# First q and k products by thirds, two weight slices loaded on ScalarE's queue, the values' weights split earlier and on GpSimd

### What does this kernel compute?

```python
# layer 0, per graph (512 nodes, width 384, 12 heads of 32); layer 1 is alike, with a mask and other scales
q = (x @ Wq.T).reshape(b, n, 12, 32)
k = (x @ Wk.T).reshape(b, n, 12, 32)
v = (x @ Wv.T + bv).reshape(b, n, 12, 32)
scores = jnp.einsum('bqhd,bkhd->bhqk', q, k) * 384 ** -0.5 + (adj + adj)[:, None]
p = jax.nn.softmax(scores, axis=-1)                # rows of zeros only are handled apart
out = jnp.einsum('bhqk,bkhd->bqhd', p, v).reshape(b, n, 384)
x = _layernorm(x + out @ Wo.T + bo)
```

### What was edited?

Wq's and Wk's first slices are loaded from ScalarE's queue. Wv is loaded ahead of the second rows of adj; its low part is made by GpSimd, ahead of the splits of the rest of Wq and Wk. The q and k products for the first scores run third by third, all three kinds of product for a third as soon as it is there. Dummy products of the identity stand between the thirds (7 and 3) and around the first scores (7 before, 8 behind). The counts in the waits for GpSimd's splits rise by one; ScalarE enters the first unit after Wv's low part, and waits for the rest of Wk ahead of its first copy to oT instead, where that part of Wk lay.

```diff
                 if i > SECOND_PIECES:
-                    sp.wait_ge(w_pool_out.sem, i - FIRST_PIECES)
+                    sp.wait_ge(w_pool_out.sem, i - FIRST_PIECES + 1)
                 load_weight(i)
 ...
                 if starting:
-                    sp.wait_ge(w_pool_out.sem, 1)
+                    sp.wait_ge(w_pool_out.sem, 2)
                     sp.wait_ge(first_lo_out.sem, 1)
 ...
                 if starting:
-                    sp.wait_ge(w_pool_out.sem, 3)
+                    sp.wait_ge(w_pool_out.sem, 4)
                     load_xin(1)
 ...
                     if switching:
-                        sp.wait_ge(w_pool_out.sem, 6)
+                        sp.wait_ge(w_pool_out.sem, 7)
                         load_adj(nxt, 0)
 ...
                 sp.dma_start(xT_raw[:, t], x_turned[0, P * t:P * t + P]).then_inc(xT_loaded[t].sem, DMA)
-                if t != 1:
-                    load_weight(t // 2)
             sp.dma_start(adj_raw[:, 0, :], nodes(adj, first)[:, 0, :]).then_inc(first_rows_loaded.sem, DMA)
+            load_weight(2)
             sp.dma_start(adj_raw[:, 1, :], nodes(adj, first)[:, 1, :]).then_inc(raw_loaded.sem, DMA)
-            for i in (2, 3, 4):
+            for i in (3, 4):
                 load_weight(i)
 ...
                 pool.wait_ge(w_pool_hi.sem, n + 1)
+                pool.tensor_tensor(lo, landed, hi.bitcast(F32), ALU.subtract).then_inc(w_pool_out.sem, 1)
+
+            def low_part_of_first_values():
+
+                hi, lo, landed = parts_of(2)
+                pool.wait_ge(first_hi_out.sem, 3)
                 pool.tensor_tensor(lo, landed, hi.bitcast(F32), ALU.subtract).then_inc(w_pool_out.sem, 1)
 ...
                 make_bias(Unit(0, 0), c)
+            low_part_of_first_values()
             split_weight(3)
 ...
-            def first_query_product(ps_job):
-
-                pe.wait_ge(first_hi_out.sem, 1)
-                for t in range(G):
+            def first_products(m, ps_job, thirds):
+
+                for t in thirds:
                     pe.wait_ge(xT_first_hi.sem, t + 1)
-                    pe.matmul(ps_job, w_hi[:, 0, t, 0:P], xT_hi[:, t, :], start=(t == 0), stop=False)
-                    if t < G - 1:
-                        warm_up(5)
-                pe.wait_ge(first_lo_out.sem, 1)
-                for t in range(G):
-                    pe.matmul(ps_job, w_lo[:, 0, t, 0:P], xT_hi[:, t, :], start=False, stop=False)
-                for t in range(G):
+                    pe.wait_ge(first_hi_out.sem, m + 1)
+                    pe.matmul(ps_job, w_hi[:, m, t, 0:P], xT_hi[:, t, :], start=(t == 0), stop=False)
+                    pe.wait_ge(first_lo_out.sem, m + 1)
+                    pe.matmul(ps_job, w_lo[:, m, t, 0:P], xT_hi[:, t, :], start=False, stop=False)
                     pe.wait_ge(job_out["x"].sem, t + 1)
-                    mm = pe.matmul(ps_job, w_hi[:, 0, t, 0:P], xT_lo[:, t, :], start=False, stop=(t == G - 1))
+                    mm = pe.matmul(ps_job, w_hi[:, m, t, 0:P], xT_lo[:, t, :], start=False, stop=(t == G - 1))
                 return mm
+
+            def first_queries_and_keys():
+
+                q_ps, k_ps = seat("q", Unit(0, 0), 0), seat("k", Unit(0, 0), 0)
+                first_products(0, q_ps, (0,))
+                warm_up(7)
+                first_products(0, q_ps, (1,))
+                warm_up(3)
+                first_products(1, k_ps, (0, 1))
+                first_products(0, q_ps, (2,)).then_inc(job_ready["q"].sem, 1)
+                first_products(1, k_ps, (2,)).then_inc(job_ready["k"].sem, 1)
 ...
                     m = "qk".index(kind)
-                    if kind == "q" and i == unit.layer == unit.graph == 0:
-                        mm = first_query_product(ps_job)
+                    if unit.layer:
+                        pe.wait_ge(job_hi["x"].sem, job_hi["x"].at(unit, C))
                     else:
-                        if unit.layer:
-                            pe.wait_ge(job_hi["x"].sem, job_hi["x"].at(unit, C))
-                        else:
-                            pe.wait_ge(job_out["x"].sem, job_out["x"].at(unit, G))
-                        if unit.layer or i:
-                            pe.wait_ge(w_pool_out.sem, 5 + m if unit.layer else 1 + m)
-                        else:
-                            pe.wait_ge(first_lo_out.sem, 1 + m)
-                        mm = products(ps_job, [cols(t, m, (P * i, P * i + P)) for t in w],
-                                      [cols(t, (0, N)) for t in xT], part, of, late=1,
-                                      wait_for_low=low_part_of_x(unit, C) if unit.layer else None)
+                        pe.wait_ge(job_out["x"].sem, job_out["x"].at(unit, G))
+                    if unit.layer or i:
+                        pe.wait_ge(w_pool_out.sem, 6 + m if unit.layer else 2 + m)
+                    mm = products(ps_job, [cols(t, m, (P * i, P * i + P)) for t in w],
+                                  [cols(t, (0, N)) for t in xT], part, of, late=1,
+                                  wait_for_low=low_part_of_x(unit, C) if unit.layer else None)
                 elif kind == "v":
                     if i == 0 and part == 0:
-                        weights_split, count = (w_pool_out, 4) if unit.layer else (first_lo_out, 3)
-                        pe.wait_ge(weights_split.sem, count)
+                        pe.wait_ge(w_pool_out.sem, 5 if unit.layer else 1)
                     mm = products(ps_job[:, 0:D], [cols(t, (P * i, P * i + P)) for t in xT],
 ...
                     if i == 0:
-                        pe.wait_ge(w_pool_out.sem, 3)
+                        pe.wait_ge(w_pool_out.sem, 4)
                         pe.wait_ge(att_hi_out.sem, att_hi_out.at(unit, G))
 ...
                     pe.matmul(ps_s[:, n % GH, 0:P], ident[:], ident[:], start=True, stop=True)
+
+            def fill(times):
+
+                for _ in range(times):
+                    pe.matmul(seat("v", Unit(0, 0), 0)[:, 0:P], ident[:], ident[:], start=True, stop=True)
 ...
             warm_up(12)
-            for step in first_steps():
-                if step == 0:
-                    score(Unit(0, 0), 0)
-                elif not isinstance(step, int):
-                    for part in range(PARTS[step[0]]):
-                        side_job(*step, part)
+            first_queries_and_keys()
+            fill(7)
+            score(Unit(0, 0), 0)
+            fill(8)
             units(unit)
 ...
         def _(act):
+            def load_weight(i):
+
+                source, _, columns, landed = pieces[i]
+                act.dma_start(landed[:, :, columns], features(source)[:, :, columns]).then_inc(w_loaded[i].sem, DMA)
+
             def split_weight(i):
 ...
                     act.wait_ge(att_lo_out.sem, att_lo_out.at(before, g + 1))
+                elif g == 0:
+                    act.wait_ge(w_pool_out.sem, 3)
                 act.activation(oT[:, g, :], seat("o", unit, g), ACT.Copy).then_inc(o_out.sem, 2)
 ...
+            for i in range(2):
+                load_weight(i)
             for t in range(G):
                 act.activation(xT_hi[:, t, :], xT_raw[:, t, :], ACT.Copy).then_inc(xT_first_hi.sem, 1)
-                if t != 1:
-                    split_weight(t // 2)
+                if t < 2:
+                    split_weight(t)
             for step in first_steps():
 ...
                     job(*step)
-            act.wait_ge(first_lo_out.sem, 3)
-            act.wait_ge(w_pool_out.sem, 2)
+            act.wait_ge(first_lo_out.sem, 2)
+            act.wait_ge(w_pool_out.sem, 1)
             units(unit)
 ...
                                   ALU.subtract).then_inc(job_out["x"].sem, 1)
-                if t != 1:
-                    split_weight(t // 2)
+                if t < 2:
+                    split_weight(t)
             for step in first_steps():
                     maxima(Unit(0, 0), step)
-                    if step == 3:
-                        split_weight(2)
                 else:
```

### Where does the old version spend its time?

One profiled execution on the slowest core, in us unless ns is written; L12 is line 12 of the kernel. 1 busy time (PEld: TensorE's weight loads), 2 busy tenths in 40 slices (PEclk: granted clock), 3 DMA queues, 4 the chain that ended last, 5 costly groups with the idle time before them and its releaser, 6 DMA issues.

```text
span 288.7 us, 6452 instructions; the slowest of 8 cores (286.1 to 288.7 us)
## 1 busy us (share of the span) xinstructions
PE 268.1 (93%) x2180; PEld 179.5 (62%) x2180; DVE 226.9 (79%) x589; ACT 227.6 (79%) x557; POOL 113.7 (39%) x105
## 2 busy tenths in 40 slices
PE   7879999999999989899999998999999998989980
PEld 7649575587666568467657655867756655445660
DVE  1293788877479899587689889996698999989983
ACT  3443999998699896577888999678789799987732
POOL 1492871811129750859537513222209001021032
PEclk9977999999999999979999999999999999999997
DMA  6984189678058186068227709307525708457302
GB/s 175 277 131 164 38 236 202 138 166 200 2 128 200 50 205 169 14 164 201 75 73 172 194 13 207 76 1 167 126 76 129 161 3 191 103 130 164 111 2 110
DMA packets 18689, 37.14 MB, mean 129 GB/s; under 512 B 4320, under 2 KB 10208, under 8 KB 18656
## 3 DMA queue, kind: packets, MB, share of 16 engines
q1 hardware_dynamic: 18656, 36.72, 52.3%
HBM read 12.06 MB, written 1.57 MB: 47 GB/s over the span
## 4 chain that ended last, share of the span: by engine, by line
PE 66%; DVE 8%; SPq 7%; ACT 6%; DMA 4%; issue 4%; POOL 2%; ACTq 0%; DVEq 0%
PE ps_work L720 28%; PE ps_s L839 13%; PE ps_work L847 11%; SPq L485 7%; PE ps_work L866 5%; PE ps_work L878 5%; ACT minus_s L981 4%; DVE minus_s L1081 3%; DMA turned_probs<-in_x_turned_dram 2%; DMA raw<-in_L_gnn_Wq_dram 2%; DVE swapped L1100 1%; ACT turned_probs L995 1%; PE ps_work L895 1%; PE ps_work L754 1%; POOL w_lo L555 1%
## 5 line engine op out<-in xcount | busy, mean ns | idle before, releaser
L981 ACT ACTIVATE minus_s<-minus_s,minus_max 128x512 f32<-128x512 f32 x192 | 137.5, 718 | 20.2 <-DVE minus_max L1081 19.6
L1081 DVE CUSTOM_DVE_ANT_0 minus_s<-ps_s,bias 128x512 f32<-128x512 f32 x192 | 122.8, 683 | 37.6 <-PE ps_s L839 31.8
L847 PEld LDWEIGHTS ps_work<-ident,minus_s 128*128 128x128 f32 x416 | 46.7, 140 | 29.4 <-issue 19.7
L847 PE MATMUL ps_work<-ident,minus_s 128*128 128x128 f32 x416 | 61.7, 278 | 3.4 <-ACT minus_s L981 1.2
L839 PE MATMUL ps_s<-k_sb,q_sb 32*128 32x512 f32 x384 | 61.0, 649 | 2.3 <-DVE minus_max L1081 1.5
L995 ACT ACTIVATE turned_probs<-ps_work 128x512 f32<-128x512 f32 x91 | 53.6, 589 | 12.0 <-PE ps_work L847 11.3
L1100 DVE STREAM_TRANSPOSE swapped<-minus_s 128x512 f32<-128x512 f32 x88 | 57.2, 685 | 6.9 <-ACT minus_s L981 6.9
L981 ACT ACTIVATION_READ_ACCUMULATOR minus_s<-minus_s,minus_max 128x1 f32 x192 | 37.2, 194 | 0.0
L839 PEld LDWEIGHTS ps_s<-k_sb,q_sb 32*128 32x128 f32 x384 | 17.3, 183 | 16.6 <-issue 9.2
L582 POOL TENSOR_SCALAR bias<-raw 128x512 f32<-128x512 f32 x8 | 15.5, 1932 | 28.3 <-DMA raw<-in_adj_dram 17.6
L878 PE MATMUL ps_work<-moved_probs,v_sb 128*32 128x256 f32 x352 | 21.3, 382 | 0.6 <-DMA moved_probs<-swapped 0.5
(11 more groups left out here) (100 smaller groups left out, 347.4 us busy)
## 6 DMA issues: line engine op xcount, KB each, us to landing
moved_probs<-swapped SPq DMA_DIRECT2D x176, 128.0 KB, 2.4
raw<-in_adj_dram SPq DMA_DIRECT2D x7, 512.0 KB, 4.1
x_rows<-in_x_dram SPq DMA_DIRECT2D x2, 768.0 KB, 10.0
out_dram<-x_rows SPq DMA_DIRECT2D x8, 192.0 KB, 1.9
turned_probs<-in_x_turned_dram SPq DMA_DIRECT2D x3, 256.0 KB, 5.4
scratch<-in_x_turned_dram SPq DMA_DIRECT2D x1, 768.0 KB, 6.0
turned_probs<-in_L_gnn_Wv_dram SPq DMA_DIRECT2D x1, 576.0 KB, 8.0
x_rows<-in_L_gnn_Wo_dram SPq DMA_DIRECT2D x1, 576.0 KB, 10.9
```

Of the source, the lines that this page charges most:

```text
L847: mm = pe.transpose(to[:, P * kc:P * kc + P], probs[:, t // GH % HELD, t % GH, P * kc:P * kc + P], ident[:])
L981: act.activation(probs[:, t // GH % HELD, t % GH, :], minus_s[:, t // GH % HELD, t % GH, :], ACT.Exp, bias=minus_max[at], scale=-1.0, accu ...
L1081: dve.tensor_tensor_reduce(minus_s[:, t // GH % HELD, t % GH, :], ps_s[:, t % GH, :], bias[:, 2 * half + c, :], -1.0, BIG, ALU.add, ALU.mi ...
```

### What were the times without the change?

| what | value |
|---|---|
| time, median of 3 runs | 292.1 us (291.96 to 292.62) |
| the profiled execution's own time | 290.51 us |
| its span, slowest core (core 6) | 288.7 us (all cores 286.1 to 288.7) |
| PE busy | 268.1 us (93%) |
| DVE busy | 226.9 us (79%) |
| ACT busy | 227.6 us (79%) |
| POOL busy | 113.7 us (39%) |
| mean granted TensorE clock, core 6 | 0.975 |

### What was predicted before the run?

TensorE, busy for 93% of the span, was taken to set the end. Value products' start 3.1 + clock 1.7 - GpSimd's later work 0.5 = 4.3 us faster, giving 287.8 us, range 285.8 to 290.6 us.

### Did it help?

The kernel now needs 0.71% less time.

| what | before | changed |
|---|---|---|
| time, median of 13 runs | 291.54 us | 288.98 us |
| ratio to before, with its 95% interval | 1 | 0.9929 (0.9907 to 0.9952) |
| the profiled execution's own time | 290.51 us | 288.78 us |
| its span, slowest core | 288.7 us (core 6) | 287.0 us (core 4) |
| PE / DVE / ACT / POOL busy | 268.1 / 226.9 / 227.6 / 113.7 us | 269.6 / 225.1 / 227.6 / 115.5 us |

A forecast was written before the change was run, and what follows sets the result against it.

The forecast's parts named there:

- The value products were to start 3.1 us earlier: First unit: the 36 value products were put at 16.8 us instead of 19.95 us, a gain of 3.1 us.
- Wv's low part was to be ready near 16.5 us: On GpSimd, behind two bias blocks: started near 13 us, taking 3 to 4 us, Wv's low part ends near 16.5 us.
- The first scores were to start 1.7 us earlier: By thirds, most products between 9.34 and 13.12 us move ahead of the last third; first scores start about 1.7 us earlier.
- The dummies were to lie in waits and cost nothing: On TensorE: the dummy products lie in waits and cost nothing on the path.
- The clock was counted at 1.7 us of at most 2.5 us: Value products: no idle time before them and dummies in gaps may keep the clock up; 1.7 us counted of up to 2.5.
- 0.5 us were to be given back by GpSimd's later work: GpSimd's other splits and bias blocks come 2 to 3 us later, may hold back the third wave of scores; costs 0.5 us.
- Later units were not to absorb the gain: Units after the start: no reason to absorb the 4.3 us, as their waits are on each other.
- The way to the other side: Two-queue loads bring x's last third or adj's second half some 4 us late: 293.2 us; chance of slower 0.07.

### Why the forecast had the right direction but twice the size

**The main cause.** The forecast was 287.8 us with a range of 285.8 to 290.6 us, 4.3 us faster than the 292.1 us then known; the measured 288.98 us lies in the range, with half of the gain. The change made the kernel faster because the 36 first value products run at the full TensorE clock. Their granted clock was 0.50 on every core at 20 to 22 us before and is 1.00 after, and the 36 products take 6.57 us instead of 9.01 us on the slowest cores. This was shown in both directions. The kernel before with 15 dummies added around its first eight scores, and nothing else changed, kept the clock and took 0.9935 of its time (0.9899 to 0.9971), where the whole change takes 0.9929 (0.9907 to 0.9952). The changed kernel without its 15 dummies around the first scores lost the clock and took 1.0012 (0.9978 to 1.0046). What TensorE did ahead of the fall was to wait for VectorE's maxima between single scores, 7 matmul records in 2 us; on five of the eight cores it then waited for Wv's low part as well.

The Trainium skill, page "TensorE: Matmul & The Clock Gate", section "HAM oscillation — how this bites in real kernels", tells of a kernel whose TensorE waits for loads between bursts of matmuls and is gated back to half its clock each time. The traces agree that waits between matmuls cost half the clock, with 0.50 where they stood bare and 1.00 where dummies filled them; but here they were short waits between single scores, and one longer wait of 1.90 us by itself left the clock at 1.00.

**The value products were to start 3.1 us earlier.** This step failed, and it is the one that halved the gain. They start 0.3 us earlier by the median of the cores (19.80 against 20.08 us), and 0.2 us later on the slowest core. The 3.1 us were counted from the low part's end alone. TensorE's own order was left out: the second four scores stand ahead of the products, and on the slowest core before they ended only 0.87 us ahead of them, so 1.7 us earlier scores allow 2.6 us at most. The two halves of the step fared differently.

- Wv's low part was to be ready near 16.5 us. It is ready at 17.76 us by the median, 2.1 us earlier than before, as GpSimd starts on it at 15.1 us, not at 13 us: the high part on ScalarE comes only behind k's copy. The length, taken as 3 to 4 us, was 2.64 us. It is no longer what the products wait for. With it put back on VectorE the products started 1.1 us later and the ratio was 0.9954 (0.9908 to 1.0000), so the move is worth about 1.1 us of third-wave start, in a kernel that has the dummies.
- The first scores were to start 1.7 us earlier. They start 0.6 us later (14.85 against 14.28 us).

**The dummies were to lie in waits and cost nothing.** This step failed too, and it is why the first scores came late. TensorE works in a fixed order, so a dummy costs nothing only where the next real instruction could not have started. There are 25 new dummies: 7 and 3 between the thirds, 7 ahead of the first scores and 8 behind them. On the slowest core the first 7 stand ahead of the second third, whose high part of x was ready before they began; the 3 stand ahead of the k products, which start 0.9 us after Wk's low part is out; and the 7 ahead of the first scores hold these back 0.7 us behind k's copy. Each dummy is two matmul records, and seven take 1.56 us. Without the 7 ahead of the scores the ratio was 0.9896 (0.9845 to 0.9947); without the 10 between the thirds as well it was 0.9871 (0.9817 to 0.9925), the first scores started at 12.91 us, 1.4 us ahead of the kernel before, and the products at 17.83 us, 2.3 us ahead. These intervals overlap that of the changed kernel; the median core's span, as a mean over the runs, tells them apart: 285.6 us, then 283.9 and 283.4 us, against 287.1 us before. So the order by thirds does give most of the forecast start, and the same change's dummies took it back. The clock held in both runs: the 8 dummies behind the first scores sufficed there.

**The clock was counted at 1.7 us of at most 2.5 us.** The size was too small: from the first value product to the third wave of scores it is 7.79 us instead of 10.05 us, 2.3 us. Of the two reasons given for it, the dummies in the gaps are the one that the runs bear out. That the products no longer wait is not: with the 15 dummies around the scores left out the low part was ready 2.1 us ahead of the products and the clock fell all the same, and with the low part back on VectorE the products waited and it held.

**0.5 us were to be given back by GpSimd's later work.** At the third wave nothing was. GpSimd's last bias block ends at 26.73 us and its reader starts at 29.16 us.

**Later units were not to absorb the gain.** This failed in part. The third wave is 2.5 us earlier (0.3 + 2.3), and the time of the slowest core fell by 2.1 us, with an interval from 1.4 to 2.7 us, so by the time alone it may have come through whole. The median core's span fell by less: 287.1 to 285.2 us in the two profiles, and 287.1 to 285.6 us as a mean over the runs, which is 1.5 us of the 2.5 us. By the cores' medians the lead is whole up to 110 us (the 73rd of the 192 maxima starts at 107.66 instead of 110.19 us) and is 1.6 us at 147 us. In between TensorE waits for GpSimd, which first has to split layer 1's Wq, and that for its load; this is the changed kernel's chain there (core 4):

```profile
108.75 4.57 DMA raw<-in_L_gnn_Wq_dram
...
113.39 2.12 POOL w_hi L552
...
115.57 2.66 POOL w_lo L554
...
118.64 0.59 POOL rstd L614
...
120.88 0.52 PE ps_work L767 x3
```

TensorE's idle time ahead of this product was 0 to 1.5 us on the eight cores before and 0 to 1.7 us after. How much of the lost microsecond is lost there was not tried.

**The way to the other side** was that loads on two queues delay x or adj. x's last block is finished 1.2 us later (10.74 against 9.50 us), and the second bias block from adj 1.4 us later (13.82 against 12.38 us), both off the path. The load is not what delays x's block on the slowest core: its copy starts at 9.47 us, right behind Wk's split (8.82 to 9.34 us), which the change puts ahead of it on ScalarE. With the two slices back on SyncE's queue the ratio was 0.9935 (0.9898 to 0.9973): the second queue neither harmed nor helped measurably in this kernel.

**Why the time still lay in the range.** The range was wide enough for half the gain, and the errors did not all go one way: the start brought 2.8 us less than forecast, the clock 0.6 us more, and the 0.5 us given back did not show at the third wave. That part is luck.

### What carries over to other kernels?

Look at the granted clock of the stretch as well as at who waits for whom: where dense matmuls follow a sparse stretch, a few dummies in that stretch can be worth more than an earlier operand, here 2.3 us against 0.3 us. Then check each group of dummies by itself: on an engine with a fixed order they are free only if they end before the next real operand is ready, and a dummy that is a link of the chain of waits, ahead of work that is ready, is a cost. When an operand is made ready earlier, name what its reader waits for next; here it was TensorE's own queue, 2.1 us behind the operand. And follow the gain to the end on the median core too: a lead at the start can be partly lost in a later wait.

### What did the runs show of the hardware?

With the low part on VectorE, the slowest core's TensorE stood idle for 1.90 us ahead of the value products (0.23 us busy in 20 to 22 us), and its granted clock stayed at 1.00 before, in and behind that wait. The slowest core of the kernel before had an idle stretch of only 0.87 us there, and three of its cores none, but behind a sparse stretch, and all fell to 0.50. So a single wait was not what cost the clock at the start of the kernel. Later the runs don't tell so clearly: at about 120 us the clock stayed at 1.00 behind an idle stretch of 1.69 us on core 0 of the changed kernel, and fell to 0.50 behind one of 1.29 us on core 4 of the run with the low part on VectorE.

Operations of VectorE and GpSimd that subtract or combine two SBUF tensors delay each other, and it is the one that starts second that is delayed. GpSimd's low part of 128x768 took 1.81 to 1.85 us where it did not begin within VectorE's low part of Wv, and 2.82 to 2.85 us where it did. VectorE's low part of Wv (128x1152) is longer by about the time that a GpSimd operation begun ahead of it goes on: 1.35 us where that ended 0.1 us into it (core 6 of the kernel before with dummies), 2.22 us where it ended 1.0 us into it (core 6 of the kernel before), and 3.01 us where it ended 1.8 us into it (core 4 with dummies and the low part on VectorE). The Trainium skill, page "SBUF — State Buffer", section "Who interferes with whom", says that a VectorE instruction with two SBUF inputs contends with a GpSimd instruction that reads SBUF, and that the order of issue decides which one blocks. The traces agree.
